# A deformable convolution kernel: the first phase reordered, and TensorE's side work laid over all eighteen steps of a block

## The edit

First phase: image 0's blocks 5 to 11 are loaded between the first four table writes, not all ahead of them, and the zeros around the table are written after the seventh table write. The weights are turned in three pieces behind q = 19, 20 and 21. The sums of the last half block are left to stage b's first block, as every later block now leaves its second half's shift, sum and carry to the next block. In stage b the turns of rows lie at steps 0, 2, 4, 5, 6 (before: two at 0, two at 2, one at 4) and the convolution's twelve pieces at steps 8 to 17 (before: 5 to 14). VectorE's ten coordinate operations move from steps 2 on to steps 5 on, and the small memset beside each of them goes. ScalarE finishes the first half of a group once its own sum is done.

```diff
-TURN_AT = (0, 0, 2, 2, 4)
-COPY_AT = (2, 2, 4, 4, 6)
-DIFF_AT = (4, 6, 7, 8)
-CONV_AT = [(5, 5, 6, 7, 8, 8), (9, 10, 11, 12, 13, 14)]
-SHIFT_AT = (10, 16)
-SUM_AT = (10, 16)
-TAKE_AT = 13
-CARRY_AT = 17
-LATE_TAKE_AT = 1
-MASK_AT = 2
-COORDS_AT = 2
+TURN_AT = (0, 2, 4, 5, 6)
+TURN_IN = (0, 0, 0, 1, 0)
+COPY_AT = (2, 4, 6, 7, 8)
+DIFF_AT = (6, 8, 9, 10)
+CONV_AT = [(8, 8, 9, 10, 11, 12), (13, 14, 15, 16, 17, 17)]
+SHIFT_AT = 14
+SUM_AT = 14
+TAKE_AT = 17
+LATE_SHIFT_AT = 1
+LATE_SUM_AT = 1
+LATE_CARRY_AT = 2
+LATE_TAKE_AT = 4
+MASK_AT = 5
+COORDS_AT = 5
 NEXT_AT = 3
...
         z_bank = [zo, xt[:, :, :].rearrange("p r c -> p (r c)")]
-        t_bank = [xt[:, :, :], zo[:, :].rearrange("p (r c) -> p r c", r=2)]
+        t_bank = [zo[:, :].rearrange("p (r c) -> p r c", r=2), xt[:, :, :]]
...
         multiplied = sem("multiplied")
+        half_summed = sem("half_summed")
         acc_free = sem("acc_free")
...
         W_BANKS = HALVES * TAPS // 2
+
+        def w_after(q):
+            return range(max(0, 4 * (q - (2 * BPI - 5))), min(W_BANKS, 4 * (q - (2 * BPI - 6)))) if q > 2 * BPI - 6 else ()
...
             sp.dma_start(ident[:, :], ident_in).then_inc(loaded_conv, 16)
-            for i in range(3):
+            for i in range(2):
                 load_block(i)
...
                              allow_slow_non_contiguous=True).then_inc(loaded_small, 16)
-            for i in range(3, BPI):
+            for i in range(2, 5):
                 load_block(i)
             sp.wait_ge(filled, 1)
-            pad_table(0)
             for i in range(BPI):
                 write_table(0, i, i % 2)
+                for k in range(5 + 2 * i, min(7 + 2 * i, BPI)):
+                    load_block(k)
+                if i == BPI // 2:
+                    pad_table(0)
                 if i > 0:
...
         def _(act):
-            def copy_rows(a, par, v, banks, first):
+            def copy_rows(a, par, v, bank):
...
                 act.wait_ge(xt_ready, a * VISITS + (v + 1))
-                bank = banks[(first + v) % len(banks)]
                 rows = min(2, ROWS + 1 - 2 * v)
...
             def finish_group(b, h):
-                act.wait_ge(multiplied, b * TRIPLES + (TAPS * (h + 1) + 2))
+                act.wait_ge(half_summed, b * GROUPS + (h + 1))
                 act.wait_ge(out_free, b * GROUPS + (h + 1))
...
                                      bias=bn_bias[:, 0:1], scale=bn_scale[:, 0:1])
+                act.wait_ge(multiplied, b * TRIPLES + (TAPS * (h + 1) + 2))
                 nc.scalar.activation(out_sb[h][:, 1, :], acc[1][:, 0:GPIX], ACT.Relu,
...
                     if with_a and s == COPY_AT[v]:
-                        copy_rows(b + BPI, par, v, t_bank, 0)
-                if with_a and s in SHIFT_AT:
-                    shift_partials(b + BPI, SHIFT_AT.index(s), z_bank[SHIFT_AT.index(s)])
-                if with_a and s == CARRY_AT and not (last_a and par == 1):
-                    carry_rows(b + BPI, par)
+                        copy_rows(b + BPI, par, v, t_bank[TURN_IN[v]])
+                if with_a and s == SHIFT_AT:
+                    shift_partials(b + BPI, 0, z_bank[0])
+                if left and s == LATE_SHIFT_AT:
+                    shift_partials(b + (BPI - 1), 1, z_bank[1])
+                if left and s == LATE_CARRY_AT and not last_a:
+                    carry_rows(b + (BPI - 1), 1 - par)
                 if left and s == MASK_AT:
...
             nc.scalar.activation(bn_t[:, 1, :], bn_t[:, 0, :], ACT.Sqrt).then_inc(bn_root, 1)
-            for q in range(2 * BPI):
+            for q in range(2 * BPI - 1):
                 shift_partials(q // 2, q % 2, z_first[q % 2])
...
                     copy_first(q + 2)
-            sigmoid(BPI - 1)
-            for k in range(W_BANKS):
-                act.wait_ge(w_turned, k + 1)
-                nc.scalar.copy(w_cko[:, 2 * k:2 * k + 2, :].rearrange("p g o -> p (g o)"),
-                               w_bank[k % 4]).then_inc(w_copied, 1)
-            act.wait_ge(x_loaded[0], 32)
-            nc.scalar.copy(xbuf[1][:, :, 0:2 * W], xbuf[0][:, :, PIX:PIX + 2 * W]).then_inc(carried, 1)
+                for k in w_after(q):
+                    act.wait_ge(w_turned, k + 1)
+                    nc.scalar.copy(w_cko[:, 2 * k:2 * k + 2, :].rearrange("p g o -> p (g o)"),
+                                   w_bank[k % 4]).then_inc(w_copied, 1)
             act.wait_ge(setup_done, 1)
...
             step_b(0, 0, 0, False, False)
-            stage_b(0, 0, True, False, False)
-            stage_b(1, 1, True, True, False)
-            with act.Fori(1, (BLOCKS - BPI) // 2 - 1) as pair:
+            with act.Fori(0, (BLOCKS - BPI) // 2) as pair:
                 for par in range(2):
                     stage_b(pair * 2 + par, par, True, True, False)
-            for par in range(2):
-                stage_b(BLOCKS - BPI - 2 + par, par, True, True, False, last_a=True)
-            stage_b(BLOCKS - BPI, 0, False, True, False)
+            stage_b(BLOCKS - BPI, 0, False, True, False, last_a=True)
             stage_b(BLOCKS - BPI + 1, 1, False, False, False)
...
                             lerp(b + 1, 1 - par, 0, j)
-                        if left and s >= COORDS_AT and TRI * (s - COORDS_AT) + j < MATH:
-                            coordinate(b + (BPI - 1), TRI * (s - COORDS_AT) + j)
+                        step = TRI * (s - COORDS_AT) + j
+                        spaced = left and 0 <= step < MATH
+                        if spaced:
+                            coordinate(b + (BPI - 1), step)
                         mix(b, par, s, j)
-                        give_way((TRI * s + j) % 9)
+                        if not spaced and not (last and s > TRIPLES - RING):
+                            give_way((TRI * s + j) % 9)
                     if with_a and s in DIFF_AT:
...
                     all_differences(q + 2)
-            take_offsets(BPI - 1, 1, z_first[1])
-            for k in range(MATH):
-                coordinate(BPI - 1, k)
             for j in range(TRI):
                 lerp(0, 0, 0, j)
-            stage_b(0, 0, True, False, False)
-            stage_b(1, 1, True, True, False)
-            with dve.Fori(1, (BLOCKS - BPI) // 2) as pair:
+            with dve.Fori(0, (BLOCKS - BPI) // 2) as pair:
                 for par in range(2):
...
-            def turn_rows(a, par, visits, banks, first):
-
-                for v in visits:
-                    bank = banks[(first + v) % len(banks)]
-                    pe.wait_ge(xt_free, a * VISITS + (v + 1))
+            def turn_rows(a, par, visits, banks, free):
+
+                for v, bank in zip(visits, banks):
+                    pe.wait_ge(xt_free, a * VISITS + (v + free))
                     for j in range(min(2, ROWS + 1 - 2 * v)):
...
                 for oh in range(HALVES):
+                    if tap == TAPS - 1 and oh == 1:
+                        mm.then_inc(half_summed, 1)
                     for half in range(HALVES):
...
-            def stage_b(b, par, with_a, last):
+            def stage_b(b, par, with_a, left, last):
                 for s in range(TRIPLES):
...
                         multiply(b, s)
+                    if left and s == LATE_SUM_AT:
+                        sum_taps(b + (BPI - 1), 1, z_bank[1])
                     if with_a and s == TURN_AT[0]:
                         await_rows(b + BPI, par)
+                        pe.wait_ge(z_free, b * 2 + (2 * BPI + 1))
+                    if with_a and s == TURN_AT[3]:
                         pe.wait_ge(z_free, b * 2 + (2 * BPI + 2))
...
                         if with_a and s == TURN_AT[v]:
-                            turn_rows(b + BPI, par, [v], t_bank, 0)
+                            turn_rows(b + BPI, par, [v], [t_bank[TURN_IN[v]]], 1 if v > 2 else 2)
+                    if with_a and s == CONV_AT[0][0]:
+                        pe.wait_ge(xt_free, b * VISITS + (VISITS * (BPI + 1) + 2))
                     for part in range(2):
-                        if with_a and s == CONV_AT[part][0]:
-                            pe.wait_ge(xt_free, b * VISITS + (VISITS * BPI + 2 + VISITS - 1 + part))
                         for g in range(HALVES * 3):
...
                                 convolve(b + BPI, par, part, z_bank[part], g)
-                    if with_a and s in SUM_AT:
-                        sum_taps(b + BPI, SUM_AT.index(s), z_bank[SUM_AT.index(s)])
+                    if with_a and s == SUM_AT:
+                        sum_taps(b + BPI, 0, z_bank[0])
...
                         at = (r - (top_row + ky - 1)) * W
-                        mm = nc.tensor.matmul(z_first[q % 2][0:3 * DXP, at:at + (stop - r) * W],
+                        mm = nc.tensor.matmul((z_first[q % 2] if q < 2 * BPI - 1 else z_bank[1])[0:3 * DXP, at:at + (stop - r) * W],
                                               woff_c[:, half * 3 + ky, :],
...
+            def turn_weights(banks):
+
```

(48 more changed lines are left out.)

## The computation

```python
om = _conv3x3(x, w_off) + b_off[None, :, None, None]
off_x, off_y, mask = om[:, 0:K], om[:, K:2 * K], jax.nn.sigmoid(om[:, 2 * K:3 * K])
sy = off_y + ky[None, :, None, None] + gy[None]
sx = off_x + kx[None, :, None, None] + gx[None]
val = jax.vmap(_bilinear_sample)(x, sy, sx) * mask[:, None]
out = jnp.einsum('nckhw,ock->nohw', val, w.reshape(COUT, CIN, K))
inv = gamma * jax.lax.rsqrt(var + EPS)
return jax.nn.relu(out * inv[None, :, None, None] + (beta - mean * inv)[None, :, None, None])
```

## The kernel as it stood

| | |
|---|---|
| median of 3 runs | 3920.05 us (3915.66 to 3931.76) |
| profiled execution: time, span | 3917.99 us, 3915.4 us |
| TensorE (PE) busy | 3551.5 us, 91% |
| VectorE (DVE) busy | 3164.4 us, 81% |
| GpSimd (POOL) busy | 2812.5 us, 72% |
| ScalarE (ACT) busy | 2209.1 us, 56% |
| DMA moved | 1518.82 MB, mean 388 GB/s |
| gathers of corners | 2592 DMAs, 1359.12 MB |
| chain that ended last | issue 29%, DMA 28%, PE 24%, POOL 9%, DVE 6% |

### One profiled run, no edit

How to read it: one execution, slowest core, us unless ns; L and a number is a source line. 1 busy time by engine, 2 the same in 40 slices (tenths; PEclk the granted TensorE clock), 3 DMA queues, 4 the chain that set the end, 5 groups by cost and what they waited for, 6 DMA issues and landing times.

```text
span 3915.4 us, 63471 instructions
## 1 busy us (share of the span) xinstructions
PE 3551.5 (91%) x14830; PEld 2243.7 (57%) x14830; DVE 3164.4 (81%) x8651; ACT 2209.1 (56%) x4273; POOL 2812.5 (72%) x2600
## 2 busy tenths in 40 slices
PE   8999898998999889999899998998999888888888
PEld 6665565655655556565565565655655555555555
DVE  4588787877878778778788787877978888888887
ACT  4466564655556556555555565655656555555555
POOL 0477777777777778777777777777777776776775
PEclk9999999999999999999999999999999999999999
DMA  8799999999999999999999999999999999999997
GB/s 286 257 403 410 410 364 387 404 392 403 392 386 409 359 410 373 401 391 401 396 396 389 410 388 380 409 381 409 389 410 411 409 409 398 395 393 404 395 397 310
DMA packets 456643, 1518.82 MB, mean 388 GB/s; under 512 B 48729, under 2 KB 74329, under 8 KB 456025
## 3 DMA queue, kind: packets, MB, share of 16 engines
q0 software_dynamic: 373248, 1359.12, 88.0%
q1 hardware_dynamic: 83060, 156.79, 11.2%
HBM read 1399.51 MB, written 115.62 MB: 387 GB/s over the span
## 4 chain that ended last, share of the span: by engine, by line
issue 29%; DMA 28%; PE 24%; POOL 9%; DVE 6%; ACT 2%; POOLq 1%; SPq 1%; DVEq 0%; ACTq 0%
DMA corners<-corner_table,idx_cur 28%; PE acc L740 15%; POOL corners L371 9%; DVE val L589 4%; PE vt L729 3%; DVE corners L580 2%; PE zo L696 1%; PE zo L811 1%; PE acc L811 1%; PE xt L696 1%; ACT val L418 1%; POOLq L369 1%; ACT val_c L425 0%; DMA corner_table<-trow 0%; PE vt L798 0%
## 5 line engine op out<-in xcount | busy, mean ns | idle before, releaser
L371 POOL DMA_INDIRECT corners<-corner_table,idx_cur x2592 | 2810.5, 1084 | 1071.0 <-issue 805.7
L740 PE MATMUL acc<-val_c,w_cko 128*128 128x384 f32 x6912 | 2457.5, 501 | 7.9 <-ACT val_c L425 7.9
L580 DVE SCALAR_TENSOR_TENSOR corners<-corners,wts_cur 128x512 f32<-128x512 f32 x2592 | 1925.7, 743 | 442.5 <-DMA corners<-corner_table,idx_cur 251.4
L740 PEld LDWEIGHTS acc<-val_c,w_cko 128*128 128x128 f32 x6912 | 1292.3, 196 | 753.1 <-issue 77.5
L418 ACT ACTIVATE val<-corners,wts_cur 128x256 f32<-128x256 f32 x2592 | 1233.7, 507 | 825.6 <-DVE corners L580 673.7
L589 DVE SCALAR_TENSOR_TENSOR val<-corners,wts_cur,val 128x256 f32<-128x256 f32 x2592 | 1237.1, 477 | 201.2 <-ACT val L418 200.6
L729 PE MATMUL vt<-ident,val 128*128 128x128 f32 x5184 | 824.8, 282 | 331.1 <-DVE val L589 329.0
L425 ACT COPY val_c<-vt 128x768 f32<-128x768 f32 x864 | 689.8, 798 | 585.9 <-PE vt L729 583.4
L729 PEld LDWEIGHTS vt<-ident,val 128*128 128x128 f32 x5184 | 608.8, 143 | 678.2 <-DVE val L589 464.6
L595 DVE MEMSET breath<- 128x16 f32 x2592 | 186.6, 72 | 0.0
L430 ACT ACTIVATE out_sb<-acc,bn_bias,bn_scale 128x384 f32<-128x384 f32 x96 | 64.1, 667 | 198.9 <-PE acc L740 198.8
(11 more groups left out here) (76 smaller groups left out, 765.0 us busy)
## 6 DMA issues: line engine op xcount, KB each, us to landing
corner_table<-trow SPq DMA_DIRECT2D x48, 1536.0 KB, 14.1
corners<-corner_table,idx_cur POOLq DMA_INDIRECT x2592, 12.3
out<-out_sb SPq DMA_DIRECT2D x96, 384.0 KB, 8.7
xbuf<-in_x SPq DMA_DIRECT2D x60, 384.0 KB, 7.6
corners<-in_x SPq DMA_DIRECT2D x12, 768.0 KB, 9.8
xbuf<-in_x SPq DMA_DIRECT2D x3, 864.0 KB, 11.3
trow<-in_L_conv_w SPq DMA_DIRECT2D x2, 1152.0 KB, 12.0
xbuf<-in_x SPq DMA_DIRECT2D x3, 672.0 KB
```

What stands on the lines that cost most here:

```text
L371: nc.gpsimd.indirect_dma_start(out=corners[:, slot, j, :], out_offset=None, in_=tables[m], in_offset=bass.IndirectOffsetOnAxis(ap=idx_cur[ ...
L580: nc.vector.scalar_tensor_tensor(rows[:, :, 0, :], rows[:, :, 1, :], wts_cur[par][:, col:col + 1], rows[:, :, 0, :], ALU.mult, ALU.add).th ...
L740: mm = nc.tensor.matmul(acc[oh][:, 0:GPIX], w_cko[:, half * TAPS + tap, oh * P:(oh + 1) * P], val_c[s % 2][:, half, :], start=(tap == 0 an ...
```

## Measured

Change in run time: +1.4%.

The change made the kernel 1.4% slower: 3974.75 us (median of 4 runs, 3964.49 to 3982.5) against 3917.86 us, a ratio of 1.0141 (95% interval 1.0124 to 1.0158). The profiled execution took 3964.49 us, its span 3962.4 us.

A forecast was written before the change was run, and what follows sets the result against it. TensorE was taken to bound the first phase, with DMA near its limit in the blocks with side work. Gains of 10 + 8 = 18 us and a likeliest 6 us gave 3896 us, between 3870 and 3920.

The forecast's parts named there:

- between nothing and 20 us: Blocks with side work: gain expected from the smoother order of TensorE's convolution pieces, 6 us as the likeliest.
- The strongest way to the other side: Late convolution pieces reach step 17; starving the gathers' ring by 1 us in each of 36 blocks loses 36 us: 3938 us.
- The first phase: Before the blocks with side work: 10 us from an earlier first table write plus 8 us at its end, 18 us.
- The 10 us: First phase's start: first table write queues behind five loads, not all twelve and the zeros, landing about 10 us earlier.
- a wait of 12.7 us: First phase's end: value transposes at 170.73 us, 12.7 us behind the sums; without coordinates and weights there, about 8 us net gained.
- the smoother order of TensorE's work: Blocks with side work: moved convolution pieces, 0.65 us each beside 2.58 us of products, gain nothing to 20 us, likeliest 6.

## Review

### Why the prediction was wrong

**The main cause.** The changed kernel leaves out the small memset beside each of VectorE's ten coordinate operations. With nothing else altered but these memsets put back, it took 3911.59 us in place of 3974.75: 63 us, more than the whole loss of 57 us against the kernel before (3917.86). The loss is in the even blocks (the first of the two blocks in a turn of the loop): they took 84.9 us each, and 80.8 with the memsets back (odd ones 77.9 and 79.0). How it comes about the trace of the changed kernel shows. VectorE runs for some 6.5 us on instructions that read two operands from SBUF, without a gap; one gather that GpSimd issues meanwhile takes 6.57 to 7.47 us, where most take 0.94, in every even block with side work from block 2 on. The DMA engines then run dry (128 GB/s for 4 us in block 12, after 409), the ring of gathered corners empties, and six steps later VectorE waits for corners (3.57 and 4.08 us in block 12): steps 12 and 13 of even blocks took 7.1 and 7.5 us, and 3.2 and 3.6 with the memsets back; 2.7 us of that came back as a longer step 14.

That the memsets are worth this time is shown; what exactly a held-up gather waits for is not. In the changed kernel these gathers all end 0.93 to 0.95 us after a memset starts. But with the memsets put back, six gathers still took 6.10 to 10.92 us over five to ten memsets each, and in the kernel before, with the coordinates at step 5 and the memsets left out inside the loops, gathers of 3.4 to 11.9 us ended at these steps without any memset. The Trainium skill, "SBUF — State Buffer", section "Who interferes with whom", says that a VectorE instruction with two SBUF inputs contends with a GpSimd instruction that reads SBUF, not with one that only writes it, since its second input comes through a shared read interface. The trace agrees only in part: the gather of 7.45 us in block 12 lay under two-input instructions alone, and so did the one just before it, which took 0.94 us. Which port is involved no run here shows.

**Why in these steps.** An even block begins with a loop's turn, at which VectorE and then ScalarE wait without a semaphore (4.65 to 4.88 us on VectorE over the turns of the changed kernel, 4.36 and 3.56 us on ScalarE in block 12). VectorE then catches up without a pause, in steps 4 to 11. Before, the coordinates lay at steps 2 to 5, partly inside the waits; the change put them in the middle of the catching up. In the kernel before, with the memsets left out inside the loops, some 5 us are left for the memsets at steps 2 to 5 and some 42 us at steps 5 to 8, once 19 us of longer waits at the loop's turn are taken off; the first is not clear of the noise, the second is. Moving the coordinates while the memsets were kept cost nothing (3903.87 us against 3917.59). So it is the two edits together, and the memset is the one that decides.

**The step of the prediction that failed.** It gave the blocks with side work "between nothing and 20 us" of gain, argued from TensorE's convolution pieces alone (0.65 us each, beside 2.58 us of products in a step). The missing memsets, which the description of the change names, got no term at all, neither gain nor loss. A memset of 0.07 us looks free, and in the timeline it runs beside the lerp that follows; its use was only to be seen in GpSimd's gathers. Where the sum has a gain of 6 us for these blocks, the term left out cost 63 us.

**The strongest way to the other side** that was named (late convolution pieces starving the ring, 3938 us) was not it: the changed kernel with the memsets back has the same convolution pieces at the same steps and took 3911.59 us.

**The first phase** was to give 18 us: 10 from a first table write that lands earlier, 8 at the phase's end. The two profiled executions show 2: the first mix of block 0 started at 164.84 us before and at 162.76 after. The 10 us did not last. The chain of the changed kernel there:

```profile
31.37 11.09 DMA corner_table<-trow
...
46.20 12.20 DMA corner_table<-trow
...
98.30 2.59 PE acc L819 x10
...
159.34 0.60 PE zo L721 x6
```

TensorE starts earlier (38.43 us busy of the first 50, against 30.90), but then table writes of 11.09 and 12.20 us lie on the chain, with the loads that were moved between them, and what came earlier is waited for again: the same convolution starts at 97.94 us before and at 98.30 after.

At the phase's end the prediction counted a wait of 12.7 us, from the last sums at 158.07 us to "the first value transposes" at 170.73, and took off 4 us for the weights turned elsewhere. That wait was misread: 170.73 us is where the chain comes back to TensorE, at its sixth pair of value transposes. The first pair, before and after:

```profile
165.48 0.41 PE L729 MATMUL vt<-ident,val 128*128 128x128 f32 x2 [2.27 <-DVE val L589]
163.39 0.66 PE L731 MATMUL vt<-ident,val 128*128 128x128 f32 x2 [2.28 <-DVE val L594]
```

So the wait was 7.4 us, and part of it is lerp and mix, which stay. The turned weights among the convolutions cost TensorE 4.20 us (1.88, 1.86 and 0.46), as foreseen. They lie ahead of the sums of the last half block but one, which started at 154.78 us before and at 159.34 after; and VectorE's first lerps still stand behind the take of these sums in program order. So the lerps started only 1.9 us earlier (161.99 and 160.12 us).

Even this is not seen later. In the six traces with the old first phase the first mix started at 164.84 to 173.59 us, in the two with the new one at 162.76 and 163.45; but the last mix of block 0 ended at 234.7 to 243.4 us with the old, and at 238.1 and 236.8 with the new.

**What the rest is worth.** With the memsets back, all else in the change together gave 0.31% (ratio 0.9969, interval 0.9948 to 0.9989): about 12 us, between 4 and 20, where 24 were predicted. But the coordinates' later place alone, put into the kernel before with its memsets, gave 0.51% (3903.87 us, interval 0.9929 to 0.9969), about 14 us. So no run shows that the new first phase and the smoother order of TensorE's work, the two terms of the prediction, gave anything; they were not run apart.

### What to carry to other kernels

Before an instruction that seems to do nothing is taken out, look at the engine beside it: here ten memsets of 0.07 us a block on VectorE were worth 63 us, and that shows only in GpSimd's longest instruction, in the DMA rate of that stretch and in a wait six steps later. Where work is moved into a stretch in which an engine runs without a gap, look at what the other engines do in that stretch. And an edit that changes the number of instructions in or ahead of a loop can cost tens of us at the loop's turn (some 50 us here): compare step 0 of the loop's blocks in both traces before believing any other reason. A chain's first line of a kind need not be the first instruction of that kind: look for that one in the timeline.

### What the runs showed of the hardware that was not expected

- A turn of VectorE's loop costs some 4.75 us of waiting that no semaphore explains. When the kernel before lost the ten memsets both in the block written out ahead of the loop and in each block inside it, a second wait of 3.75 to 4.09 us followed three instructions later, at all 16 turns. When the memsets were kept ahead of the loop and left out inside it, the second wait went, and some 50 us with it, and the first rose to 5.68 to 6.18 us. Whether it is the fetching of instructions no run shows.
- A gather that GpSimd issues while VectorE runs two-input instructions without a gap can take 7.45 us, where most take 0.94 us. Such a stretch alone does not decide it: the gathers at 1160.03 and 1161.56 us of the changed kernel (1.22 and 0.94 us) began once the last of the coordinates' four one-input operations had ended, and lay under two-input instructions without a gap too. Nor are one-input operations enough to let a gather through: the gather of 3.41 us at 1154.26 us, in the kernel before with the coordinates at step 5 and the memsets left out inside the loops, lay also over two tensor_scalars and a cast.
